# Output product of the feed-forward stage in two fp16 halves; keys of the first stage scaled by two engines

### What does this kernel compute?

```python
def xattn0(hidden, ctx, mask):            # 32 batches, 100 tokens, 361 context rows, 512 features
    q = rmsnorm((hidden @ Wq + bq) per head) * qn_w        # 16 heads of 128
    k = rmsnorm((ctx @ Wk + bk) per head) * kn_w           # 4 key heads, each used by 4 query heads
    v = ctx @ Wv + bv
    return softmax(q k^T / sqrt(128) + mask) v @ Wo

def ffn0(x):
    z = x @ ternary(W_syn).T + b_syn                       # 2048 hidden values
    thresh = 204th largest of each token's z
    hidden = where(z >= thresh, relu(z), 0)
    return layernorm(x + hidden @ ternary(W_out).T + b_out) * gamma + beta

# ternary(W) = clip(round(W / mean|W|), -1, 1) * mean|W|
x = x + xattn0(layernorm(x), ctx, mask)
x = x + ffn0(layernorm(x))
x = x + xattn1(layernorm(x), ctx, mask_B)                  # int8-like queries and output
x = x + ffn1(layernorm(x))                                 # sum of 8 factors
```

### Which lines change?

In stage two the output product takes the turned hidden values as a high and a low fp16 half, two matmuls a block in place of one in fp32, with the ternary weights in fp16. ScalarE scales the values while evicting them by a factor made once from a bound on z; POOL makes both halves; the factor is undone where VectorE adds the residual. The product of tile t-2 now stands behind the first quarter of the next z product, a tile later than before. In stage one POOL scales one key block and VectorE two; a broadcast of the queries' norms moves ahead of two turns; the context is loaded ahead of x, behind a smaller clear. Semaphores of the sync engine are merged. Operand views are cut with "..." here.

```diff
@@ first stage, order of TensorE
-            todo += only(ahead, ("cT", n, 2), ("cT", n, 3)) + [("V", j, 2)] + T_(0, 0, 1) + [("bc", 3)]
+            todo += only(ahead, ("cT", n, 2), ("cT", n, 3)) + [("V", j, 2), ("bc", 3)] + T_(0, 0, 1)
@@ first stage, loads
-            sp.dma_start(x_in[:], x[0:GB].rearrange("b s d -> s b d")).then_inc(x_ld, 16)
...
-            sp.wait_ge(pad_set, 2)
+            sp.wait_ge(pad_set, 1)
             load_context(0, 0)
...
+            for dst, src in kv_loads[:2]:
+                sp.dma_start(dst, src).then_inc(kv_in, 16)
+            sp.dma_start(x_in[:], x[0:GB].rearrange("b s d -> s b d")).then_inc(x_ld, 16)
...
-            nc.vector.memset(c_in[:], 0.0).then_inc(pad_set, 1)
+            nc.vector.memset(c_in[96:EW, :, EN - 1, :], 0.0).then_inc(pad_set, 1)
@@ first stage, POOL and VectorE scale the keys
             def scale_keys(n):
                 pool.wait_ge(kss_set, n * (EN + 1) + (EN + 1))
-                for e in range(EN):
-                    last = nc.gpsimd.tensor_tensor(kb[:, e, :]..., kb[:, e, :]..., k_ss[:, e, :]..., ALU.mult)
-                last.then_inc(kn_set, 1)
+                nc.gpsimd.tensor_tensor(kb[:, 0, :]..., kb[:, 0, :]..., k_ss[:, 0, :]..., ALU.mult).then_inc(kn_set, 1)
...
             def key_inverse(n):
                 dve.wait_ge(ksq_set, n * (EN + 1) + (EN + 1))
                 nc.vector.reciprocal(k_ss[:], k_ss[:]).then_inc(kss_set, 1)
+                dve.wait_ge(kss_set, n * (EN + 1) + (EN + 1))
+                for e in range(1, EN):
+                    last = nc.vector.tensor_tensor(kb[:, e, :]..., kb[:, e, :]..., k_ss[:, e, :]..., ALU.mult)
+                last.then_inc(kn_set, 1)
@@ second stage, POOL
+            def split_hidden(t, n):
+                at = slice(n * 4, (n + 1) * 4)
+                if n == 0 and not (isinstance(t, int) and t == 0):
+                    pool.wait_ge(o_full, t)
+                hold(pool, hT_set, t * ZB + (n + 3), passed)
+                nc.gpsimd.tensor_copy(h_hi[:, at, :], hT[:, at, :]).then_inc(hhi_set, 1)
+                pool.wait_ge(hhi_set, t * ZB + (n + 1))
+                nc.gpsimd.tensor_tensor(h_lo[:, at, :], hT[:, at, :], h_hi[:, at, :], ALU.subtract).then_inc(hlo_set, 1)
+
             def tile(t, k, prev, prev2, more_z, more_ln):
                 if prev2:
-                    finish(t - 2)
+                    finish_first(t - 2)          # finish, cut in two: bias and residual
+                if prev:
+                    for n in range(ZB):
+                        split_hidden(t - 1, n)
+                if prev2:
+                    finish_rest(t - 2)           # gamma, beta
@@ second stage, ScalarE evicts the turned hidden values
-                nc.scalar.copy(hT[...], tb[n % 2]...).then_inc(hT_set, 1)
+                act.wait_ge(hlo_set, t * ZB + (n + 1))
+                nc.scalar.activation(hT[...], tb[n % 2]..., ACT.Identity, scale=h_up[:, 0:1]).then_inc(hT_set, 1)
@@ second stage, VectorE: after the residual product, and the bound, once
-                nc.vector.scalar_tensor_tensor(y[:], ob[:], scale[:, 1:2], xr[:], ALU.mult, ALU.add).then_inc(ob_free, 1)
+                nc.vector.scalar_tensor_tensor(y[:], ob[:], h_down[:], xr[:], ALU.mult, ALU.add).then_inc(ob_free, 1)
...
+            nc.vector.tensor_reduce(syn_top[:], syn_b[:], AX.X, ALU.max, apply_absolute_value=True).then_inc(thr_set, 1)
...
+            nc.vector.tensor_scalar(top_t[:], scale[:, 0:1], float(D), syn_top[:], ALU.mult, ALU.add).then_inc(thr_set, 1)
...
+            nc.vector.tensor_scalar(top_t[:], top_t[:], 1e-20, 1.0 / TOP, ALU.max, ALU.mult).then_inc(thr_set, 1)
...
+            nc.vector.reciprocal(h_up[:], top_t[:]).then_inc(scale_set, 1)
+            nc.vector.tensor_scalar(h_down[:], top_t[:], scale[:, 1:2], None, ALU.mult).then_inc(scale_set, 1)
@@ second stage, TensorE
             def hidden_out(t):
                 pe.wait_ge(ob_free, t + 1)
                 for n in range(ZB):
-                    pe.wait_ge(hT_set, t * ZB + n + 3)
+                    pe.wait_ge(hlo_set, t * ZB + (n + 5))
                     for c in range(4):
                         m = n * 4 + c
-                        mm = nc.tensor.matmul(ob[:], hT[:, m, :], w_out[:, m, :], start=m == 0, stop=m == NC_ - 1)
+                        for half in (h_hi, h_lo):
+                            mm = nc.tensor.matmul(ob[:], half[:, m, :], w_out[:, m, :], start=m == 0 and half is h_hi,
+                                                  stop=m == NC_ - 1 and half is h_lo)
                 mm.then_inc(o_full, 1)
...
             def tile(t, k, prev, prev2, more_z, more_ln):
                 if more_z:
                     hidden_in(t + 1, 0)
+                if prev2:
+                    hidden_out(t - 2)
+                if more_z:
                     hidden_in(t + 1, 1)
                 if prev:
                     count_bad(t - 1)
...
                 if prev:
                     hidden_turn(t - 1, 2)
                     hidden_turn(t - 1, 3)
-                    hidden_out(t - 1)
 
             tiles(pe, tile)
+            hidden_out(TILES - 2)
             count_bad(TILES - 1)
```

More of the change, by code:

```diff
@@ L160, in phase_a @@
         c_ld = [sem(f"c_ld{k}") for k in range(2)]
-        c_st, passed_sp = sem("c_st"), sem("passed_sp")
+        c_st = sem("c_st")
         r_ld, r_st, res_set = sem("r_ld"), sem("r_st"), sem("res_set")
@@ L216, in store_context @@
                 for b in range(2):
-                    hold(sp, t_free[b], tn[b].at(part, g, ("cT", jn, 2 + b)) + 1, passed_sp)
-                hold(sp, c_st, 16 * n + 16, passed_sp)
+                    hold(sp, t_free[b], tn[b].at(part, g, ("cT", jn, 2 + b)) + 1, passed)
+                hold(sp, c_st, 16 * n + 16, passed)
                 sp.dma_start(ctxT[bass.ds(n, 1)].rearrange("o p c -> (o p) c"), cT[:, jn % 2].rearrange("p c e -> p (c e)")).then_inc(c_st, 16)
@@ L227, in _ @@
                         (wv[:], Wv.rearrange("(c p) n -> p c n", p=P)), (bv_r[:], bv.partition_broadcast(EW)), (kw[:], column(kn_w, P)))
+            for dst, src in kv_loads[:2]:
+                sp.dma_start(dst, src).then_inc(kv_in, 16)
+            sp.dma_start(x_in[:], x[0:GB].rearrange("b s d -> s b d")).then_inc(x_ld, 16)
             q_loads = ((bq_c[:], column(bq, P)), (qw[:], column(qn_w, P)))
-            for loads, loaded in ((kv_loads, kv_in), (q_loads, q_in)):
+            for loads, loaded in ((kv_loads[2:], kv_in), (q_loads, q_in)):
                 for dst, src in loads:
@@ L299, in scale_keys @@
                 pool.wait_ge(kss_set, n * (EN + 1) + (EN + 1))
-                for e in range(EN):
-                    last = nc.gpsimd.tensor_tensor(kb[:, e, :].rearrange("p (h d) -> p h d", h=KV), kb[:, e, :].rearrange("p (h d) -> p h d", h=KV),
-                                                   k_ss[:, e, :].unsqueeze(2).to_broadcast([EW, KV, HD]), ALU.mult)
-                last.then_inc(kn_set, 1)
+                nc.gpsimd.tensor_tensor(kb[:, 0, :].rearrange("p (h d) -> p h d", h=KV), kb[:, 0, :].rearrange("p (h d) -> p h d", h=KV),
+                                        k_ss[:, 0, :].unsqueeze(2).to_broadcast([EW, KV, HD]), ALU.mult).then_inc(kn_set, 1)
             scale_keys(0)
@@ L536, in key_inverse @@
                 nc.vector.reciprocal(k_ss[:], k_ss[:]).then_inc(kss_set, 1)
+                dve.wait_ge(kss_set, n * (EN + 1) + (EN + 1))
+                for e in range(1, EN):
+                    last = nc.vector.tensor_tensor(kb[:, e, :].rearrange("p (h d) -> p h d", h=KV), kb[:, e, :].rearrange("p (h d) -> p h d", h=KV),
+                                                   k_ss[:, e, :].unsqueeze(2).to_broadcast([EW, KV, HD]), ALU.mult)
+                last.then_inc(kn_set, 1)
             def evict_value(part, g, jn, e, k):
@@ L834, in step @@
                     if i == 0:
-                        pe.wait_ge(kn_set, g * GB + (jn + 1) if part else 1)
+                        pe.wait_ge(kn_set, g * (2 * GB) + 2 * (jn + 1) if part else 2)
                     pe.wait_ge(t_free[b], tn[b].at(part, g, u))
@@ L942, in phase_b @@
     UP = 1024.0
+    TOP = 16384.0
     ZB = N // 512
@@ L953, in phase_b @@
         neg, tern = sb("neg", [P, NC_ * D], BF16), sb("tern", [P, NC_ * D], BF16)
-        w_syn, w_out = sb("w_syn", [P, DC, N], F16), sb("w_out", [P, NC_, D])
+        w_syn, w_out = sb("w_syn", [P, DC, N], F16), sb("w_out", [P, NC_, D], F16)
         syn_b, out_b, gam, bet = sb("syn_b", [P, N]), sb("out_b", [P, D]), sb("gam", [P, D]), sb("bet", [P, D])
@@ L960, in phase_b @@
         z_scale = sb("z_scale", [P, 1])
+        syn_top, top_t, h_up, h_down = sb("syn_top", [P, 1]), sb("top_t", [P, 1]), sb("h_up", [P, 1]), sb("h_down", [P, 1])
         x_in, xn = sb("x_in", [P, D]), sb("xn", [P, D])
@@ L977, in phase_b @@
         h, hT = sb("h", [P, N]), sb("hT", [P, NC_, P])
+        h_hi, h_lo = sb("h_hi", [P, NC_, P], F16), sb("h_lo", [P, NC_, P], F16)
```

(56 more changed lines are left out.)

### Where does the old version spend its time?

One profiled execution on the slowest core, in us unless ns is written; L12 is line 12 of the kernel. 1 busy time (PEld: TensorE's weight loads), 2 busy tenths in 40 slices (PEclk: granted clock), 3 DMA queues, 4 the chain that ended last, 5 costly groups with the idle time before them and its releaser, 6 DMA issues. The chain is left out here.

```text
span 4363.9 us, 62604 instructions
## 1 busy us (share of the span) xinstructions
PE 4080.0 (93%) x19148; PEld 2238.9 (51%) x19148; DVE 2450.1 (56%) x6098; ACT 1878.1 (43%) x4055; POOL 360.4 (8%) x289
## 2 busy tenths in 40 slices
PE   7999999999999999999994999997699999999998
PEld 3554555555555555555552444443355555555554
DVE  3534525435355254452545888885566666666665
ACT  2323424324244232332424766674245555545554
POOL 0000000000000000000001111212300000000000
PEclk9999999999999999999996999998799999999999
DMA  5113121031120311312103000001411111111110
GB/s 157 42 37 85 42 81 55 31 104 36 62 80 21 100 49 37 85 42 80 40 7 114 25 29 29 34 31 39 138 33 36 34 36 36 29 31 36 34 36 10
DMA packets 150608, 224.98 MB, mean 52 GB/s; under 512 B 8522, under 2 KB 77770, under 8 KB 149761
## 3 DMA queue, kind: packets, MB, share of 16 engines
q1 hardware_dynamic: 150401, 222.43, 16.8%
HBM read 178.96 MB, written 43.45 MB: 51 GB/s over the span
## 5 line engine op out<-in xcount | busy, mean ns | idle before, releaser
L1455 PE MATMUL b_o<-b_w_out,b_hT 128*128 128x512 f32 x800 | 353.8, 601 | 20.4 <-DVE b_y L1327 20.4
L792 PE MATMUL a_pj<-a_xT,a_wqo 128*128 128x400 f32 x1024 | 362.6, 506 | 6.8 <-issue 6.1
L828 PE MATMUL a_pj<-a_wv,a_cT 128*121 128x512 f32 x768 | 360.8, 592 | 0.0
L828 PE MATMUL a_pj<-a_wk,a_cT 128*121 128x512 f32 x768 | 354.6, 596 | 5.5 <-DMA a_kw<-in_L_xattn_kn_w_dram 5.5
L2141 PE MATMUL c_pj<-c_wvT,c_cT 128*121 128x512 f32 x768 | 352.2, 595 | 0.0
L896 PE MATMUL a_pj<-a_qo,a_wqo 128*128 128x400 f32 x1024 | 350.0, 500 | 0.7 <-DVE a_qo L597 0.7
L2138 PE MATMUL c_pj<-c_cT,c_wkT 128*128 128x361 f32 x1024 | 344.0, 474 | 0.0
L1133 ACT ACTIVATE b_sgn<-b_w_raw,b_nt 128x2048 bf16<-128x2048 f32 x150 | 299.9, 1999 | 51.7 <-DVE b_nt L1260 34.4
L357 ACT ACTIVATE a_qo<-a_pj,a_bqw,a_qw 128x400 f32<-128x400 f32 x128 | 87.5, 683 | 503.6 <-PE a_pj L792 503.6
L1779 ACT ACTIVATE c_p<-c_p,c_low 100x361 f32<-100x361 f32 x512 | 301.5, 592 | 5.7 <-DVE c_low L2019 5.3
L343 ACT COPY a_pT<-a_tb 121x384 f32<-121x384 f32 x256 | 122.3, 478 | 421.2 <-PE a_tb L872 419.7
(11 more groups left out here) (259 smaller groups left out, 6364.5 us busy)
## 6 DMA issues: line engine op xcount, KB each, us to landing
a_wqo<-in_L_xattn_Wq_dram SPq DMA_DIRECT2D x32, 1024.0 KB, 5.2
a_wqo<-in_L_xattn_Wo_dram SPq DMA_DIRECT2D x32, 1024.0 KB, 5.6
ctxT<-a_cT SPq DMA_DIRECT2D x32, 726.0 KB, 4.1
c_cT<-ctxT SPq DMA_DIRECT2D x32, 726.0 KB, 5.2
a_c_in<-in_ctx_dram SPq DMA_DIRECT2D x32, 484.0 KB
c_f_in<-in_L_ffn_factors_dram SPq DMA_DIRECT2D x8, 1024.0 KB, 5.6
a_c_in<-in_ctx_dram SPq DMA_DIRECT2D x32, 238.0 KB
a_x_in<-in_x_dram SPq DMA_DIRECT2D x8, 800.0 KB
```

What stands on the lines that cost most here:

```text
L792: last = nc.tensor.matmul(pj_bank(part, u)[:, 0:GT], wq_set(h // 4)[:, c, h % 4 * HD:(h % 4 + 1) * HD], xT[:, c, :], start=c == 0, stop=c ...
L828: last = nc.tensor.matmul(out, cT[:, jn % 2, c, e * EW:(e + 1) * EW], w[:, c, :], start=c == 0, stop=c == DC - 1)
L1455: mm = nc.tensor.matmul(ob[:], hT[:, m, :], w_out[:, m, :], start=m == 0, stop=m == NC_ - 1)
```

### How fast was the old version?

| what | value |
|---|---|
| median of 3 runs | 4366.9 us (4362.24 to 4370.11) |
| profiled execution | 4365.66 us, span 4363.9 us |
| TensorE / VectorE / ScalarE / POOL busy, whole span | 93 / 56 / 43 / 8 % |
| the same, 2600 to 2700 us (stage two) | 92.5 / 83.1 / 69.1 / 20.3 % |
| fp32 output product, line 1455, 800 records | 353.8 us |
| POOL, 128x512 fp32 operation, lines 1071 to 1077 | 1263 to 1289 ns |
| VectorE xn, line 1226, and yn, line 1338, each 128x512 fp32 | 1236 and 546 ns |
| POOL scaling of a key block, line 301 | 1039 ns, 96 times |

### Faster or slower?

Run time went up by 1.6%.

The changed kernel takes 4433.63 us (median of 4 runs, 4432.92 to 4434.3) against 4365.53 us before: ratio 1.0157, interval 1.0143 to 1.017, so 68 us slower. The profiled execution has a span of 4432.2 us and a mean granted clock of 0.952, against 0.979 before. The stages share it as follows, each beginning at its first operation on the weights: the second stage now begins 12.2 us earlier (2301.0 in place of 2313.2 us) and takes 829.1 us in place of 749.4; the third takes 1302.1 in place of 1301.3.

What follows compares the result with a forecast made beforehand. The prediction took a VectorE-TensorE loop, about 25.5 us a tile, as setting the second stage's period; +3.3 us for 22 tiles (+73), +3, -42 and -9 gave net +25 us: 4392 us, range 4330 to 4445.

Steps and rivals of the forecast that it cites:

- product on the way to the count, at full clock: Second stage: output product behind the next z product's first quarter moves the count from 2614.3 to 2614.8, +0.5 us a tile.
- half clock after the gap: Second stage: after 8 us of TensorE idling, each tile's burst starts at half clock, +2.3 us a tile.
- POOL against VectorE: Second stage: POOL's splits, some 10 us a tile, meet VectorE's yn, +0.5 us a tile.
- the chain of operations that makes the bound: Second stage: the bound's chain adds 3 us, beside the +73 us for 22 tiles.
- two engines remove nearly all: First stage: sharing the key scaling between two engines removes nearly all of TensorE's 46.0 us wait, -42 us.
- the loads and the broadcast as a gain of 9 us: First stage: the earlier broadcast and the loads give -9 us.

### Why was the prediction wrong?

The prediction was 4392 us, 25 us slower, as +76 us in the second stage and -51 us in the first. The kernel took 4433.6 us, 68 us more than before. The direction came out, and the second stage's part in size (80.5 us against 76), though with one of its terms at another place and one as a mean of two values; the first stage's gain was set four times too high.

**Main cause of the slower time: TensorE's work on the way to the count ran at half clock behind a new idle gap, 2.35 of the 3.55 us that a tile grew by.** The output product of a tile, now 32 fp16 matmuls, stands behind the first quarter of the next z product, and this waits for VectorE's low half (the low fp16 half of the next input). TensorE had nothing for 9 us before the low half and then held the whole product between it and the count of bad tokens, for which VectorE waits before it goes on (its read of the count is called the flag). That burst began at a granted clock of 0.50. With the second stage as it was and only the first stage changed the kernel took 4353.1 us, so the second stage costs 80.5 us. With the product left where it is and the idle stretch filled with 32 useless matmuls the clock was 1.00 and the time 4384.8 us, 49 us less: that is the cost of the half clock. With the product moved into the idle stretch the time was 4383.8 us, 50 us less; there TensorE stood idle for up to 6.3 us ahead of the count in its place, and the clock fell to 0.57 behind that, while a VectorE operation that POOL slows in the changed kernel (see below) was back at its old length. Neither form was as fast as the old second stage, 4353.1 us.

**Per tile, the terms of the second stage.** From flag to flag a steady tile took 25.46 us before and 29.01 after. Of the 3.55 us:

| term | forecast | measured | from |
|---|---|---|---|
| product on the way to the count, at full clock | 0.5 | 0.48 | low half to flag 10.39, and 10.87 with the gap filled |
| half clock after the gap | 2.3 | 2.35 | 13.22 against 10.87 with the gap filled |
| POOL against VectorE | 0.5 | 0.72 | flag to low half 15.07, then 15.79 |

Times 22 tiles this is 78 us, near the 80.5 us measured and the forecast 76. The start of the stage, up to its first low half, took 1.5 us more, where 3 us were put down for the chain of operations that makes the bound. The 2.35 us is a mean: tiles took turns, with the clock at 0.50 for 3.6 us of the burst in one (1.8 us lost) and for 6.0 us in the next (2.9 us lost), and it was 1.00 from 2500 to 2600 us in the run whose gap was filled. The forecast took its 2.3 us from a window of 4.5 us at half clock that it told as following the fall before 2400; that window, at 3000, stands behind another and shorter gap. Behind the gap at 2400 the trace of the kernel before has 0.50 from 2401.1 to about 2405.6, 4.5 us as well, so the figure did not suffer, but that one price would do for every tile was not so. The Trainium skill, "TensorE: Matmul & The Clock Gate", section "HAM oscillation — how this bites in real kernels", describes a kernel that starts each of its blocks at 1.2 GHz after an idle gap; the trace agrees, with 0.50 of 2.4 GHz at the start of both kinds of burst.

**POOL hit another operation than the one named.** The forecast put down 0.5 us for POOL's splits, which make the two fp16 halves, slowing VectorE's yn; it stayed at 546 ns, and the splits take 7.2 us a tile, not some 10. That the stretch grew by 0.72 us, near the 0.5, is luck. What slowed was a 128x1 operation that reads two tensors, from 159 to 789 ns (medians of 25 tiles). In the tile shown it began at 2614.13 inside a POOL subtraction of 1.15 us that began at 2613.75, and it ended when that did. With the subtraction left out it took 158 ns again and the stretch was 0.66 us shorter. ScalarE's next count of signs waits for its result. The Trainium skill, "SBUF — State Buffer", section "Who interferes with whom", says that a VectorE instruction with two SBUF inputs contends with a GpSimd instruction that reads SBUF, and that the later one waits; the trace agrees, with 630 ns.

**The step that failed: "two engines remove nearly all" of TensorE's 46.0 us wait for the scaled keys, -42 us.** The wait became 27.9 us, 16.9 for VectorE's scaling and 11.0 for VectorE's copy of probabilities, which now comes later in its order. With this part of the change alone the kernel took 4352.6 us, 13.3 us less than before. The forecast left out that the two engines hold each other up. Three operations of 1039 ns on POOL took 3.03 us; now VectorE's first block takes 0.69 us, POOL's, begun 0.04 us after it, takes 1.54 us in place of 1.04, and VectorE's second, begun 0.6 us into POOL's, takes 1.53 us in place of 0.69, of which 0.55 lie behind POOL's end. The keys are ready after 2.14 us. One after another the three would take 0.69 + 1.04 + 0.69 = 2.42 us, so only 0.3 us ran side by side; three of 0.69 us on VectorE alone would by an estimate take 2.1 us too, which no run tried.

**The second step that failed: the loads and the broadcast as a gain of 9 us.** With keys shared alone the kernel took 4352.6 us and with broadcast and loads added 4353.1 us, so the two together gave nothing clear of the noise. The broadcast shortened the wait that it answers from 11.0 to 3.9 us, but the reordered loads cost time. VectorE has the statistics of x ahead of the eviction of the turned context in its order; x now landed at 20.2 us in place of 7.9, ScalarE had its first root, which waits for those statistics, ahead of its own eviction, and the first key product moved from 21.8 to 29.3 us. With x loaded first again, and the rest of the new first stage kept, the time fell from 4353.1 to 4344.1 us. So the first stage gave 12.8 us where 51 were forecast, and that is 38 of the 42 us by which the forecast missed.

### What carries over to other kernels?

Less work on an engine that is busy nine tenths of the time is worth something only if the loop that sets the period gets shorter: follow that loop from one wait to the next, and see what stands in it after the move. A gap that grows in TensorE's schedule is not free even where the engine has time to spare: the work behind it ran at half clock here, 2.35 us a tile. Work that was made cheaper does better in the gap than behind the wait that ends it (50 us here), but look for the gap that then opens elsewhere. A wait that is removed by giving work to another engine came back here in part as that engine's own order and as contention: price both operations as they run together, and when a load is moved, look for every engine that has its first use ahead of what the critical path needs.

### What did the runs show that was not expected?

- 32 useless matmuls a tile, 7.08 us of them, made the kernel 49 us faster (4433.6 to 4384.8 us), by keeping the granted clock at 1.00.
- A 128x1 operation of VectorE can cost as much as a 128x512 one: 789 ns in place of 159 beside a POOL operation (medians of 25 tiles), where an eviction of 128x512 takes 0.75 us.
- After like gaps and ahead of the same work the clock came back at different points: after 3.6 and 6.0 us of work in turns in the changed kernel (tiles of 28.5 and 29.5 us), and with POOL's subtraction left out tiles took 27.3 to 29.1 us in one run.
- Of three multiplications of 121x512 fp32 blocks shared by two engines only some 0.3 us ran side by side (2.14 us in place of 2.42): 1544 ns on POOL, against 1039 alone, and 1530 ns on VectorE for the one that met it, against some 690 for the other.
